# Turned maxima of an attention layer issued from ScalarE's queue instead of SyncE's

## The chip, the core and the metric

The kernel runs on one core of a Trainium2 chip. Its time is device microseconds of one execution, and the figure compared is the median over runs. A profile of one execution gives the duration of every instruction and the queue from which every transfer was issued. The engines are named as the profile names them: PE is TensorE (PEld its weight loads), ACT is ScalarE, DVE is VectorE, POOL is GpSimd, SP is SyncE. An "SPq" row is a transfer being issued by SyncE's queue.

## What is computed

Eight sequences of 512 rows with 512 channels go through a layer norm, attention with 32 heads of 16 channels, a second layer norm and a residual sum, and then through a gated feed-forward part with rounded weights, again between layer norms and with a residual sum. Cut to what matters here:

```python
q, k, v = (split_heads(layernorm(x) @ W + b) for W, b in ((Wq, bq), (Wk, bk), (Wv, bv)))
scores = einsum('bhqd,bhkd->bhqk', q, k) / sqrt(16)
probs  = softmax(scores, axis=-1)              # the maximum of every query row is taken off first
ctx    = einsum('bhqk,bhkd->bhqd', probs, v)
x      = x + layernorm(merge_heads(ctx) @ Wo + bo)
x      = x + layernorm(feed_forward(layernorm(x)))
```

## The kernel before

The first two thirds of the time are the attention pass, a program written out by hand for each engine. It goes through 8 batches (numbered 0 to 7) of 32 steps (0 to 31). A step is one quarter of the keys (128) for one group of four heads, so four steps make a group, and eight groups a batch.

In a step PE does four score products (`score`, line 1224, keys on the partitions, 512 queries along the row), each into one of three PSUM banks. ACT takes each bank through an exponential (line 900), which also frees the bank. PE adds the four probabilities of the step before into the contexts (line 1240). Beside each score product PE does one product of a later group in the other orientation (line 1201), and DVE reduces it to the maximum of each query row (line 1004). What is left of the step are pieces of projections for later (line 1156). The order on PE within a step is: score 0, maximum, score 1, maximum, contexts of the step before, score 2, maximum, score 3, maximum, side pieces. Since there are three banks, score 3 of a step waits for the first exponential of that same step.

The maxima of a query row have to become one row of the score product's right operand, so that they are subtracted inside the product. For that, when the sixteen columns of maxima of a group are complete, PE transposes them (line 1213) at the end of the steps 1, 5, 9, ..., 29. DVE splits the 16 x 128 result into a high and a low half in `max_parts` (lines 1020 and 1022; the second adds one to the semaphore `rot_free`). Then `max_rows` issues two small transfers that lay these rows into `q_stack`. The first score product of that group, three steps on (steps 4, 8, ...), waits for both to land (semaphore `m_in`).

Before the change `max_rows` is issued by SP. SP's queue is in order and also carries, for each group, the nine transfers that fill the stacks (zeros, three of queries, three of keys; `fill`, lines 473, 479 and 485, which wait for PE and POOL), the moving about of denominators and contexts (`denominators_even`, `contexts_together`), the rows of x and y, and the feed-forward weights. In step 1, 5, ... the wait in `max_rows` stands behind those.

ACT's program in a step is: in some steps a copy of transposed x (`turned_high`, line 829) or of a projection (`side_high`); then the four exponentials, with a logarithm, an inverse exponential or a refinement of the denominators between them in some steps (`invert`, `invert_back`, `refine`); then in some steps a copy of the contexts or a layer norm of 128 rows (`normalise`, line 833). The rows of x are normalised behind the exponentials of steps 8, 9, 13 and 15, and PE transposes them (line 1209) ahead of the scores of steps 11, 12, 14 and 16. The rows of y are normalised behind those of steps 22 to 25, in batches 1 to 7.

Of the kernel before, what the change touches and what calls it, by code (L numbers as in the profile page):

```python
# [26 lines left out]
P = 128  # L27
# [20 lines left out]
PARTS = 2  # L48
# [91 lines left out]
def attention_pass(nc, ctx, block, ident, x, Wq, bq, Wk, bk, Wv, bv, Wo, bo, ffn_weights, ffn_scales, middle):  # L140
# [10 lines left out]
    B, S, H = x.shape  # L151
    T = S // P
    KC = H // P
    G = NH // GH
# [52 lines left out]
    q_st = sb("q_stack", [P, SETS * 2, S], F16)  # L207
# [10 lines left out]
    max_part = sb("max_parts", [GH * T, 2, PARTS, P], F16)  # L218
# [171 lines left out]
    def slots(g):  # L390
        s = g % SETS
        return slice(s * 2, s * 2 + 2)
# [40 lines left out]
    def _(sp):  # L433
# [58 lines left out]
        def max_rows(n, g):  # L492

            sp.wait_ge(rot_free, rot_at[("t", g), n] + 1)
            for r in range(PARTS):
                sp.dma_start(q_st[3 + 4 * r:P:64, slots(g), :], max_part[:, g % 2, r, :]).then_inc(m_in[g % 2], 16)
# [49 lines left out]
        def turn(b, last):  # L546
            for n in range(STEPS):
                if n % T == 0:
                    later, g = divmod(n // T + SETS - 1, G)
                    if b + later < B:  # L550
                        if b * STEPS + n:
                            sp.wait_ge(st_full, GH * (b * STEPS + n))
                        fill(b + later, g)
                if n % 8 == 5 and not last:
                    denominators_even(b * O + n // 8)
                if n % 8 == 1 and b * O + n // 8 and not (last and n > 1):
                    contexts_together(b * O + n // 8 - 1)
                if n % T == 1:
                    later, g = divmod(n // T + 1, G)
                    if b + later < B:  # L560
                        max_rows(b + later, g)
                if n % 8 == 1 and last and n > 1:
                    contexts_together(b * O + n // 8 - 1)
                if n % 8 == 5 and last:
                    denominators_even(b * O + n // 8)
                if n == 6 and b:
                    load_residual(b, 0)
                    load_residual(b, 1)
                if n == (26 if last else 25) and b:
                    load_residual(b, 2)  # L570
                    load_residual(b, 3)
                    send_rows(b, 0)
                    send_rows(b, 1)
                if n == 31 and b and not last:
                    send_rows(b, 2)
                    send_rows(b, 3)
                j = job_at(STORE_AT, b, n)
                if j is not None:
                    sp.wait_ge(quant, j + 1)
                    sp.dma_start(jobs[j][1], w_out).then_inc(quant_out, 16)  # L580
                    if j + 2 < len(jobs):
                        load_raw(j + 2)
                if n == LOAD_AT and last:

                    sp.wait_ge(side_free, side_at[("k", KC - 1), b] + 1)
                    sp.wait_ge(rot_free, rot_at[("x", T - 1), b] + 1)
                    sp.wait_ge(rows_out, T * 16)
                    sp.dma_start(ffn.x_rows[:], middle[1].rearrange("(t p) h -> p t h", p=P)).then_inc(ffn.x_in, 16)
                    sp.wait_ge(quant_out, len(jobs) * 16)
                if n == LOAD_AT + 4 and last:  # L590
                    gate_s, up_s, down_s = ffn_scales
                    sp.dma_start(ffn.gs_in[:], gate_s.rearrange("(f p) -> p f", p=P), allow_slow_non_contiguous=True).then_inc(ffn.s_in, 16)
                    sp.dma_start(ffn.us_in[:], up_s.rearrange("(f p) -> p f", p=P), allow_slow_non_contiguous=True).then_inc(ffn.s_in, 16)
                    sp.dma_start(ffn.ds_rows[:], down_s.partition_broadcast(P)).then_inc(ffn.s_in, 16)
                if last and LOAD_AT < n <= LOAD_AT + 2 * KC:
                    which, c = divmod(n - LOAD_AT - 1, KC)
                    name = ("gate", "up")[which]
                    rows, dst = ((gate_d, ffn.gate_q), (up_d, ffn.up_q))[which]
                    sp.dma_start(dst[:, c, :], rows[c * P:c * P + P, :]).then_inc(ffn.w_in[name], 16)
                if last and DOWN_AT <= n < DOWN_AT + DOWN_PARTS:  # L600
                    part = ffn.F // DOWN_PARTS
                    blocks = slice((n - DOWN_AT) * part, (n - DOWN_AT) * part + part)
                    sp.dma_start(ffn.down_in[:, blocks, :], down_d.rearrange("(f p) h -> p f h", p=P)[:, blocks, :]).then_inc(ffn.w_in["down"], 16)
                if n == 18 and b + 2 < B:
                    sp.wait_ge(rot_full, rot_at[("x", T - 1), b + 1] + 1)
                    load_x(b + 2)
# [173 lines left out]
    def _(act):  # L780
# [3 lines left out]
        def squares(n):  # L784
            i = "qkvo".index(n)
            src = raw_w[n][:].rearrange("p c n -> p (c n)")
            act.wait_ge(w_in[n], 128 if n == "o" else 16)
            if n in "qk":
                src = src.rearrange("p (a u e d) -> p a e d u", u=2, e=2, d=D)
                dst = (squares_q, squares_k)[i][:].rearrange("p c n -> p (c n)").rearrange("p (a e d u) -> p a e d u", u=2, e=2, d=D)  # L790
            else:
                if n == "o":
                    act.wait_ge(squared, i)
                dst = squares_vo[:].rearrange("p c n -> p (c n)")
            act.activation(dst, src, ACT.Square, accum_out=w_sums[:, i:i + 1]).then_inc(squared, 1)
# [61 lines left out]
        def invert_back(k):  # L857
            act.wait_ge(den_ln, k + 1)
            act.activation(rec[:], rec[:], ACT.Exp, scale=-1.0).then_inc(den_rec, 1)  # L859

        def refine(k, o):

            act.wait_ge(den_one, k + 1)
            act.activation(den[:, o % 2, :], den[:, o % 2, :], ACT.Identity, bias=two[:], scale=-1.0).then_inc(den_two, 1)

        squares("q")
        weight_high("q")
        squares("k")
# [17 lines left out]
        def turn(b, last):  # L886
            for n in range(STEPS):
                g, c = divmod(n, T)
                before = side_end(b, n - 1)
                if n in XT_AT and not last:  # L890
                    turned_high(b + 1, XT_AT.index(n))
                if before:
                    side_high(before[1], before[0], side_at[before])
                inverted = {2: b * O - 1, 12 if last else 10: b * O, 20: b * O + 1, 28 if last else 26: b * O + 2}.get(n, -1)
                turned = {2: b * O - 1, 12 if last else 10: b * O, 21: b * O + 1, 28 if last else 26: b * O + 2}.get(n, -1)
                refined = {3: b * O - 1, 13: b * O, 22: b * O + 1, 29 if last else 27: b * O + 2}.get(n, -1)
                act.wait_ge(pv_done, PV0 + b * STEPS + n - 1)
                for j in range(GH):
                    act.wait_ge(st_full, b * (GH * STEPS) + GH * n + j + 1)
                    act.activation(probs[:, n % 2, j, :], work[(b * (GH * STEPS) + GH * n + j) % RING][:], ACT.Exp, scale=float(D) ** -0.5).then_inc(p_full, 1)  # L900
                    if j == 1 and inverted >= 0:
                        invert(inverted, inverted % O)
                    if j == 1 and refined >= 0:
                        refine(refined, refined % O)
                    if j == 3 and turned >= 0:
                        invert_back(turned)
                if n % 8 == 0 and b * O + n // 8:
                    contexts_odd(b * O + n // 8 - 1)
                if n % 8 == 4:
                    contexts_even(b, n // 8)  # L910
                if n in X_NORM_AT and not last:
                    normalise("in", x_rows, xn_ready, b + 1, X_NORM_AT.index(n))
                if 22 <= n < 22 + T and b:
                    normalise("out", y, yn_ready, b - 1, n - 22)
                if last and n >= STEPS - T:
                    p = rot_at[("f", n - STEPS + T), b]
                    toks = slice((n - STEPS + T) * P, (n - STEPS + T) * P + P)
                    act.wait_ge(rot_full, p + 1)
                    act.mul(ffn.xT_h[:, 0, :, toks], rot[p % RING][:].rearrange("p (c t) -> p c t", c=KC), XS).then_inc(ffn.xTh, 1)
# [730 lines left out]
```

## Time and profile before

| | |
|---|---|
| median of 3 runs | 1544.12 us (1543.81 to 1544.7) |
| the profiled execution | 1542.6 us, of which the span from the first to the last instruction is 1540.6 us |
| PE busy | 1474.7 us, 96% of the span |
| DVE busy | 1020.3 us, 66% |
| ACT busy | 905.8 us, 59% |
| POOL busy | 788.7 us, 51% |

The busy times are sums over the whole span, the feed-forward part included. Issuing a transfer, waiting for a semaphore and branching are not counted as busy. All times below in the rows count from the start of the span.

### The profile page before, as it was taken

Reading aid. Unit: us, or ns where it says so; the run is one execution under the profiler, and the core shown is the slowest. Engines: PE = TensorE matmul, PEld = TensorE weight load, DVE = VectorE, ACT = ScalarE, POOL = GpSimd, SP = SyncE. Lnnn points to the kernel's source line nnn. Section 1 sums busy time; section 2 is a strip of 40 time slices with the busy share of each in tenths; the row PEclk is TensorE's granted clock in tenths of the full one; section 3 lists DMA queues with packets and bytes.
Section 4 is the critical chain, followed back from the end, with each engine's and each line's share of the span. In section 5 each row is a group of like instructions: output and inputs, shape, how many; then the busy total and the mean of one; then the engine's idle time right before and its main releaser. Section 6 shows DMA issues by size and latency. Waiting matters only on the chain.

```text
span 1540.6 us, 23407 instructions
## 1 busy us (share of the span) xinstructions
PE 1474.7 (96%) x8304; PEld 565.9 (37%) x8304; DVE 1020.3 (66%) x1817; ACT 905.8 (59%) x1642; POOL 788.7 (51%) x783
## 2 busy tenths in 40 slices
PE   5999999999999999999999999899999999999995
PEld 2222222222222222222222222255555555555553
DVE  5888878778888788788788788542543525345243
ACT  5577778877877877877877877822222222222221
POOL 3364756776676675676776743543323323233232
PEclk9999999999999999999999999999999999999998
DMA  6233233333333332332332325402011110102010
GB/s 170 71 78 89 53 89 86 94 83 90 93 90 84 95 91 82 97 87 78 104 80 63 97 68 157 122 22 96 28 55 62 49 55 28 56 29 84 25 55 28
DMA packets 95532, 118.00 MB, mean 77 GB/s; under 512 B 23988, under 2 KB 54708, under 8 KB 95412
## 3 DMA queue, kind: packets, MB, share of 16 engines
q1 hardware_dynamic: 95416, 116.51, 26.7%
q8 instruction: 66, 1.08, 0.3%
q14 instruction: 50, 0.41, 0.1%
HBM read 52.45 MB, written 21.50 MB: 48 GB/s over the span
## 4 chain that ended last, share of the span: by engine, by line
PE 84%; DVE 5%; ACT 4%; DMA 2%; issue 2%; SPq 2%; POOL 1%; DVEq 0%; ACTq 0%; POOLq 0%
PE ring L1585 22%; PE side L1156 18%; PE contexts L1240 14%; PE down_sums L1599 11%; PE scores L1224 10%; PE maxima_scores L1201 6%; DVE maxima L1004 2%; ACT probs L900 2%; DMA q_stack<-max_parts 1%; PE maxima_scores L1209 1%; PE ring L1567 1%; PE down_sums L1156 1%; ACT x_rows L833 1%; DMA probs<-in_L_attn_Wq 0%; SPq L479 0%
## 5 line engine op out<-in xcount | busy, mean ns | idle before, releaser
L1004 DVE TENSOR_REDUCE maxima<-maxima_scores 128x1 f32<-128x512 f32 x1024 | 652.1, 681 | 121.0 <-PE maxima_scores L1201 116.1
L900 ACT ACTIVATE probs<-scores 128x512 f32<-128x512 f32 x1024 | 553.2, 600 | 161.2 <-PE scores L1224 157.5
L1224 PE MATMUL scores<-q_stack,k_stack 64*128 64x512 f16 x1024 | 314.1, 382 | 16.0 <-DMA q_stack<-max_parts 12.1
L1435 POOL TENSOR_TENSOR fuse_low<-fuse,fuse_high 128x512 fp32r<-128x512 f32 x96 | 137.8, 1436 | 360.4 <-ACT fuse_high L1463 360.4
L1201 PE MATMUL maxima_scores<-k_stack,q_stack 64*128 64x512 f16 x1024 | 315.2, 383 | 4.8 <-DMA k_stack<-qkT 2.6
L1240 PE MATMUL contexts<-probs,v_around_ones 128*32 128x512 f32 x2048 | 272.7, 604 | 3.8 <-ACT ctx_raw L840 1.7
L1525 DVE SCALAR_TENSOR_TENSOR fuse<-ring,up_scale,gate 128x512 f32<-128x512 f32 x96 | 72.0, 750 | 302.2 <-PE ring L1585 289.6
L1463 ACT CAST fuse_high<-fuse 128x512 fp32r<-128x512 f32 x96 | 59.4, 619 | 258.7 <-PE down_sums L1599 234.9
L1224 PEld LDWEIGHTS scores<-q_stack,k_stack 64*128 64x128 f16 x1024 | 61.5, 94 | 332.7 <-ACT probs L900 245.7
L1599 PE MATMUL down_sums<-down_q,fuse_high 128*128 128x512 f32 x380 | 164.7, 433 | 0.0
L1599 PE MATMUL down_sums<-down_q,fuse_low 128*128 128x512 f32 x380 | 148.9, 392 | 0.0
L1585 PE MATMUL ring<-xT_high_ffn,gate_q 128*128 128x512 f16 x384 | 146.5, 382 | 2.4 <-DVE xT_low_ffn L1013 2.4
L1585 PE MATMUL ring<-xT_high_ffn,up_q 128*128 128x512 f16 x384 | 145.5, 379 | 0.0
L1585 PE MATMUL ring<-xT_low_ffn,up_q 128*128 128x512 f16 x384 | 145.5, 379 | 0.0
L1585 PE MATMUL ring<-xT_low_ffn,gate_q 128*128 128x512 f16 x384 | 145.5, 379 | 0.0
L1457 ACT ACTIVATE gate<-ring,gate_scale 128x512 f32<-128x512 f32 x96 | 66.0, 687 | 102.6 <-PE ring L1585 102.6
L689 POOL TENSOR_SCALAR channel_shift_bits<-channel_shift_bits 128x512 f32<-128x512 f32 x36 | 69.5, 1931 | 77.4 <-DVE channel_shift_bits L1129 75.7
L671 POOL TENSOR_TENSOR denominators<-denominators,reciprocals 128x512 f32<-128x512 f32 x32 | 40.8, 1275 | 121.6 <-ACT reciprocals L859 121.6
L713 POOL CAST qkT<-qk_sum 128x512 f16<-128x512 f32 x64 | 39.1, 612 | 88.4 <-ACT qk_sum L823 51.8
L1240 PEld LDWEIGHTS contexts<-probs,v_around_ones 128*32 128x32 f32 x2048 | 40.4, 107 | 108.3 <-issue 100.5
L1599 PEld LDWEIGHTS down_sums<-down_q,fuse_high 128*128 128x128 f32 x380 | 71.5, 188 | 21.2
L715 POOL TENSOR_TENSOR qkT<-qk_sum,qkT 128x512 f16<-128x512 f32 x64 | 75.0, 1172 | 5.1
(228 smaller groups left out, 2173.4 us busy)
## 6 DMA issues: line engine op xcount, KB each, us to landing
q_stack<-qkT SPq DMA_DIRECT2D x192, 64.0 KB, 2.0
k_stack<-qkT SPq DMA_DIRECT2D x192, 64.0 KB, 2.0
x_rows<-in_L_attn_hidden_states SPq DMA_DIRECT2D x8, 1024.0 KB, 5.4
x_residual<-in_L_attn_hidden_states SPq DMA_DIRECT2D x32, 256.0 KB, 3.0
middle_rows<-y SPq DMA_DIRECT2D x32, 256.0 KB, 3.3
x_rows_ffn<-middle_rows SPq DMA_DIRECT2D x8, 1024.0 KB, 5.6
x_residual_ffn<-middle_rows SPq DMA_DIRECT2D x8, 1024.0 KB, 7.8
out_rows<-y_ffn SPq DMA_DIRECT2D x32, 256.0 KB, 2.2
```

Of the source, the lines that this page charges most:

```text
L689: pool.tensor_scalar(w_magic, w_magic, 2.0 ** -6, 1.5 * 2.0 ** 20, ALU.max, ALU.mult).then_inc(magic, 1)
L715: pool.tensor_tensor(qkT[:, part + 1, :], qk_sum[:], qkT[:, part, :], ALU.subtract).then_inc(qk_l, 1)
L900: act.activation(probs[:, n % 2, j, :], work[(b * (GH * STEPS) + GH * n + j) % RING][:], ACT.Exp, scale=float(D) ** -0.5).then_inc(p_full, 1)
L1004: dve.tensor_reduce(maxima[:, g % 2, at:at + 1], bank[:], AX.X, ALU.max).then_inc(rot_free, 1)
L1156: mm = pe.matmul(out, left[a], right[c], start=first and i == 0, stop=last and i == 2)
L1201: mm = pe.matmul(bank[:], q_st[half, s, qc * P:qc * P + P], k_st[half, s, :], start=True, stop=True)
L1224: mm = pe.matmul(work[i % RING][:], k_st[half, s, c * P:c * P + P], q_st[half, s, :], start=True, stop=True)
L1240: mm = pe.matmul(cps[32 * j:32 * j + 32, :], v_one[:, b % 2, c, g // 2 * GH + j, pair, :].rearrange("p e d -> p (e d)"), probs[:, n % 2, j ...
L1435: pool.tensor_tensor(fuse_l[:, f % 2, :], fuse[:, f % 2, :], fuse_h[:, f % 2, :].bitcast(F32), ALU.subtract).then_inc(fl, 1)
L1525: dve.scalar_tensor_tensor(fuse[:, f % 2, :], ring[:, f % 2, 1, :], us[:, f:f + 1], gate[:, f % 2, :], ALU.mult, ALU.mult).then_inc(fused, 1)
L1585: mm = pe.matmul(ring[:, f % 2, w, :], weight[:, c, f * P:f * P + P], part[:, b % 2, c, :], start=(c == 0 and i == 0), stop=(c == KC - 1 a ...
L1599: mm = pe.matmul(acc[:, t, :], part[:, f % 2, toks], down_q[:, f, :], start=(f == 0 and i == 0), stop=(f == F - 1 and i == 1))
```

## The change

`max_rows`, the wait for `rot_free` and the two transfers behind it, is taken out of SP's program in the steps 1, 5, ..., 29 and put into ACT's, behind the fourth exponential (`j == 3`) of the same step, and behind the inverse exponential where step 21 has one. The very first call, for group 0 of batch 0, stays with SP. What is transferred, the semaphores and all other programs stay as they were.

```diff
@@ SP, turn(b, last)
                 if n % 8 == 1 and b * O + n // 8 and not (last and n > 1):
                     contexts_together(b * O + n // 8 - 1)
-                if n % T == 1:
-                    later, g = divmod(n // T + 1, G)
-                    if b + later < B:
-                        max_rows(b + later, g)
                 if n % 8 == 1 and last and n > 1:
                     contexts_together(b * O + n // 8 - 1)
@@ ACT
+        def max_rows(n, g):
+
+            act.wait_ge(rot_free, rot_at[("t", g), n] + 1)
+            for r in range(PARTS):
+                act.dma_start(q_st[3 + 4 * r:P:64, slots(g), :], max_part[:, g % 2, r, :]).then_inc(m_in[g % 2], 16)
+
@@ ACT, turn(b, last)
                     if j == 3 and turned >= 0:
                         invert_back(turned)
+                    if j == 3 and n % T == 1:
+                        later, of = divmod(n // T + 1, G)
+                        if b + later < B:
+                            max_rows(b + later, of)
```

## Rows read from the trace of the kernel before

**Rows 1.** Page, busy time: engine, us (share), instructions.
```profile
PE 1474.7 (96%) x8304; PEld 565.9 (37%) x8304; DVE 1020.3 (66%) x1817; ACT 905.8 (59%) x1642; POOL 788.7 (51%) x783
```

**Rows 2.** Page, chain that ended last, by engine.
```profile
PE 84%; DVE 5%; ACT 4%; DMA 2%; issue 2%; SPq 2%; POOL 1%; DVEq 0%; ACTq 0%; POOLq 0%
```

**Rows 3.** Windows: steps 1 to 4 of batch 3, then steps 5 to 8.
```profile
core 0: us, PE busy (x) PEld busy (x) DVE busy (x) ACT busy (x) POOL busy (x), PEclk, DMA share, GB/s
414.50:428.50 14.00, 14.00 (x91) 3.65 (x91) 12.35 (x22) 11.81 (x24) 11.00 (x9) 1.00 0.32 81
428.50:442.50 14.00, 12.63 (x84) 3.14 (x83) 11.25 (x21) 8.39 (x17) 12.83 (x20) 1.00 0.24 65
```

**Rows 4.** Waits, whole span: waiter <- releaser: total us, times, longest.
```profile
PE scores L1224 <- DMA q_stack<-max_parts: 12.1, 11, 2.0
PEld scores L1224 <- DMA q_stack<-max_parts: 20.6, 17, 2.5
```

**Rows 5.** Transfer issues by line: ns min/median/max, first and last start.
```profile
L496 SPq DMA_DIRECT2D q_stack<-max_parts x128: 540/557/588, 51.5 to 972.7; - x128
L485 SPq DMA_DIRECT2D k_stack<-qkT x192: 526/597/1604, 33.4 to 945.1; - x192
```

**Rows 6.** Timeline, batch 3, steps 5 and 6, four engines: start, us, engine, line.
```profile
430.46 1.09 ACT L900 ACTIVATE probs<-scores 128x512 f32<-128x512 f32 x2
432.08 0.39 PE L1224 MATMUL scores<-q_stack,k_stack 64*128 64x512 f16 x1
432.50 0.28 DVE L1022 SCALAR_TENSOR_TENSOR max_parts<-maxima_scores,max_parts 16x128 f16<-16x128 f32 x1
432.57 1.08 ACT L900 ACTIVATE probs<-scores 128x512 f32<-128x512 f32 x2 [1.02 <-PE scores L1224]
433.85 0.38 PE L1224 MATMUL scores<-q_stack,k_stack 64*128 64x512 f16 x1
438.18 1.16 SPq L496 DMA_DIRECT2D q_stack<-max_parts  x2
```

**Rows 7.** Chain that ended last, end of step 7 of batch 3: start, us.
```profile
438.79 1.64 DMA q_stack<-max_parts
```

**Rows 8.** Timeline, batch 3, an exponential and the score behind it, step 11.
```profile
452.91 1.09 ACT L900 ACTIVATE probs<-scores 128x512 f32<-128x512 f32 x2
453.57 0.39 PE L1224 MATMUL scores<-q_stack,k_stack 64*128 64x512 f16 x1
```

**Rows 9.** Timeline, batch 3, steps 9 and 10.
```profile
447.15 0.87 ACT L833 ACTIVATE x_rows<-x_rows,offset_in,rstd_in 128x512 f32<-128x512 f32 x1
448.16 0.28 DVE L1022 SCALAR_TENSOR_TENSOR max_parts<-maxima_scores,max_parts 16x128 f16<-16x128 f32 x1
449.51 0.38 PE L1224 MATMUL scores<-q_stack,k_stack 64*128 64x512 f16 x1
```

**Rows 10.** Timeline, batch 3, steps 13 and 14.
```profile
462.71 0.83 ACT L833 ACTIVATE x_rows<-x_rows,offset_in,rstd_in 128x512 f32<-128x512 f32 x1
463.68 0.63 PE L1209 MATMUL maxima_scores<-ident,x_rows 128*128 128x128 f32 x4 [0.34 <-ACT x_rows L833]
463.69 0.28 DVE L1022 SCALAR_TENSOR_TENSOR max_parts<-maxima_scores,max_parts 16x128 f16<-16x128 f32 x1
463.99 1.16 SPq L496 DMA_DIRECT2D q_stack<-max_parts  x2
```

**Rows 11.** Timeline, batch 3, steps 2 and 3.
```profile
418.56 1.08 ACT L900 ACTIVATE probs<-scores 128x512 f32<-128x512 f32 x2 [1.02 <-PE scores L1224]
422.34 1.08 ACT L900 ACTIVATE probs<-scores 128x512 f32<-128x512 f32 x2
423.32 0.38 PE L1224 MATMUL scores<-q_stack,k_stack 64*128 64x512 f16 x1
```

**Rows 12.** Window, batch 3, from step 2's first exponential into step 3.
```profile
418.56:424.99 6.43, 6.43 (x42) 1.66 (x40) 6.18 (x11) 6.43 (x12) 3.97 (x5) 1.00 0.34 90
```

**Rows 13.** Waits from 945 to 985 us, end of batch 7.
```profile
PEld scores L1224 <- ACT probs L900: 13.9, 21, 1.1
```

## The prediction

> **What bounds the kernel now.** I read the page first, for the engine that sets the end. PE is busy for 1474.7 of 1540.6 us, ACT for 905.8 [rows 1], and the chain that ended last runs through PE for 84% [rows 2]. The windows show what that means in the attention pass. Steps 1 to 4 of batch 3 take 14.00 us and PE is busy for all of them, at full granted clock. ACT is busy for 11.81 of the same 14.00, so it has 2.2 us to spare in four steps, and no more [rows 3]. The next four steps take about as long plus a hole: PE is busy for 12.63 of 14.00. Then I read the waits, for what makes the hole. PE waits 12.1 us in all, eleven times, for the transfer of the turned maxima, and its weight loads see the same for 20.6 us, seventeen times [rows 4]. The timeline of steps 5 to 8 shows where it comes from: DVE has the rows ready at 432.78, SP issues them only at 438.18, 5.4 us later, because its queue is in order and stands in front of key rows that POOL has not made [rows 6]. They land at 440.43 [rows 7], and PE needed them 1.4 us sooner. So SP is late in some groups and PE pays for that. This is all that the change can win back.
>
> **What it removes.** The 63 calls that move no longer stand behind SP's other work. DVE is ready at 432.78; if the transfers are issued at once and land as they do now, 1.09 us behind the end of their issue (439.34 to 440.43) [rows 6, 7], they are there at about 435.1. PE asks for them in step 8, some 4 us later. The wait is gone in every group. The gain is between 12.1 and 20.6 us [rows 4]. I take 13: the larger sum counts the usual lead of a weight load in each of its waits, and the smaller leaves out six short ones. SP itself gets 63 pairs of issues back, 1.16 us each [rows 6], and the waits ahead of them. I count that at nothing: what SP can then do sooner is hidden by the lead with which it fills the stacks, three groups ahead. Without that lead the 1.16 us would be gained again in each group that waits, 17 x 1.16 = 20 us at most.
>
> **What it adds.** The issues themselves are not free: each took 557 ns of SP's queue, 540 at least and 588 at most [rows 5], a pair 1.16 us from the first start to the last end [rows 6, 10]. ACT's queue is in order too. Behind the wait stand the next step's first exponential and everything after it. The trace shows no transfer issued by ACT. From below I bound its cost at nothing, as if only the wait counted; from above at 1.16 us and another 0.60 of one SP issue in between [rows 5]. I take 1.16, the same instruction on the other queue.
>
> *A plain group (steps 5, 17, 29 and, as a base, 1 and 21).* ACT ends its fourth exponential at 431.55 and has nothing to do until 432.57 [rows 6]. DVE's second half is done at 432.78, so ACT now waits past the time at which it would start. An issue begins 0.02 to 0.03 us behind DVE (463.97 to 463.99 [rows 10]): 432.81. Both issues are out at 433.97. An exponential starts 0.10 us after what it waits for (PE's score ends at 432.47, the exponential starts at 432.57 [rows 6]), so I give ACT 0.10 to start again: 434.07, not 432.57, a delay of 1.50 us. The exponential takes 0.60 and PE's fourth score starts 0.06 behind it (452.91 + 0.60 = 453.51, then 453.57 [rows 8]): 434.73. Today that score starts at 433.85 [rows 6]. The cover is therefore 0.62 us, and the rest, **0.88 us**, PE stands still. It is a loss for good: PE has no slack in these steps [rows 3].
>
> *Steps 9 and 25.* A layer norm of 0.87 us stands behind the fourth exponential and ahead of step 10's first. It runs from 447.15 to 448.02, in the time that ACT has to spare. DVE is ready at 448.44, so now it comes after the issues: 448.47 + 1.16 + 0.10 = 449.73, plus 0.87 less the 0.10 by which neighbours on ACT overlap, so the exponential starts at 450.50 and ends at 451.10. The score comes at 451.16, not 449.51 [rows 9]: **1.65 us**. Step 25 has the same with y, in batches 1 to 7.
>
> *Step 13.* The layer norm behind the exponentials is the one for which PE already waits: PE's transposes of x start at 463.68, 0.14 behind its end [rows 10]. It moves from 462.71 to 463.97 + 0.03 + 1.16 + 0.10 = 465.26, and all of that, **2.55 us**, goes to PE.
>
> *What ACT can't make up.* Where denominators are inverted, ACT works without a pause: of the 6.43 us from 418.56 on, through step 3, it is busy for 6.43 [rows 12]. The 1.50 us are carried along. Step 3's first exponential goes from 422.34 to 423.84 and ends at 424.44, its score would be at 424.50, and PE, itself late by 0.88, is ready at 423.32 + 0.88 = 424.20 [rows 11]: another 0.30 in steps 1, 21 and 25, and 0.20 as an estimate for step 9, 1.1 a batch. In the other groups ACT is idle again by the next step.
>
> **The sum.** A batch with everything: 5 x 0.88 + 2 x 1.65 + 2.55 + 1.1 = 11.35, and six of these (1 to 6) are 68.1. Batch 0 has no y to normalise and no inversion in step 2: 5 x 0.88 + 1.85 + 2.55 + 1.18 = 10.0. Batch 7 has no x to normalise and no call in step 29: 1.18 + 3 x 0.88 = 3.8 for its first four groups. From its step 17 the steps lack the maxima, and PE's loads wait for ACT 21 times in 40 us [rows 13]; ACT sets the pace there and the issues count nearly whole, 3 x 1.2 = 3.6. Together 85.5 us lost, 13 won, **72.5 us slower**. The profiled execution took 1542.6 us, 2.0 of it around its span; it would take 1615.1. The median of the runs shown is 1.5 above it, so the forecast is **1616.6 us**, slower by 4.7%. By the bound of nothing for an issue the same steps give 0 for plain groups, 0.49 in steps 9 and 25 (1.65 less 1.16) and 1.39 in step 13, about 15 us in all, which the 13 won nearly pay.
>
> A rule that speaks for the change: the Trainium skill, "Perfetto Trace Analysis", section "DMA Optimizations", says that where issuing is the bottleneck, spreading transfers over the engines that can issue them may help. SP's lateness in the groups of [rows 4] agrees with its condition. By this rule alone the sum would be the 13 us won; by the rows above it is 72.5 lost.
>
> **Rivals.** *Two queues in each other's way.* ACT's issues take place while SP is issuing other transfers in most groups (SP has contexts to move around step 9, keys around step 5). If the two can't issue at once, ACT's pair takes 0.60 more [rows 5] in most groups: 63 x 0.60 is 38 us, three quarters of that 28. Time 1645 to 1654. For it: single SP issues of the same kind took up to 1.60 against a median of 0.60 [rows 5], so something does hold issues up at times. Against: the 128 issues in question never took more than 0.588. The rule beside it is the Trainium skill, "Perfetto Trace Analysis", section "DMA Instruction — HWDGE (DVE, Sync)": the generator behind two sequencers is locked for one at a time, and the profiled window includes the wait for the lock. No row of this trace has two issuers, so it shows neither. Chance 0.2.
>
> *Not slower: the price on ACT is hidden.* If an issue costs ACT's queue less than 0.14 us, twice that fits in the 0.28 left between the wait's own part (432.81 + 0.10 + 0.60 + 0.06 = 433.57) and the score at 433.85 [rows 6]. Then plain groups lose nothing. Steps 9, 13 and 25 still lose 15 to 20 us over the kernel. With the upper gain of 20.6 that ends at 1539 to 1544, with 13 at 1546 to 1551. For it: nothing but that no row prices ACT's issues. Against: 540 ns, the least of 128 [rows 5]. Chance 0.05.
>
> *The transfers land too late all the same.* Then the 13 us stay: 1630. Against it stand the 4 us between 435.1 and PE's need. Chance 0.03; 0.02 is left for other ways of being slower.
>
> **How the numbers follow.** The forecast has 0.70. Its own range: without the 0.10 for starting again (6.3 us), with 0.54 an issue (2.5), without the carried delay (7.7) and with the upper gain (7.6) it is 24 us lower, 1592. Above, ACT may start again more slowly, 0.3 instead of 0.1, 13 us: 1630. The range for 8 in 10 takes in the first rival up to three quarters of the groups: 1592 to 1645. A measurement of this kernel can tell about 0.2%, 3 us, from no change. Faster 0.02 and within 0.2% 0.03, both from the hidden price; slower 0.95.
>
> **What would show it.** Right: no wait of PE for the turned maxima; in ACT's queue 126 issues of about 0.56 us, starting behind DVE's second half; behind each a wait of PE's scores for ACT's exponential, 0.9 us in plain groups and 1.6 in steps 9 and 25; PE's transposes of x in step 14 some 2.5 us later; steps 2, 6, ... longer, steps 7 and 23 shorter; the feed-forward part as before. The first rival would show issues of 0.8 us and more on ACT or longer ones on SP; the second, issues of under 0.14 us. It would be wrong if ACT's next exponential could pass the waiting issue, if the granted clock fell in the new holes, or if later steps gave time back because ACT, late, no longer makes PE wait elsewhere.

## The result, and the profile after

| | before | after |
|---|---|---|
| median of 4 runs | 1544.41 us (1543.81 to 1548.31) | 1617.59 us (1614.08 to 1619.8) |
| ratio | 1 | 1.0466 [1.0438, 1.0494] |
| the profiled execution | 1542.6 us, span 1540.6 | 1619.31 us, span 1617.3 |

The change made the kernel 73.2 us slower; 72.5 were forecast. The two profiled spans differ by 76.7 us. The starts of the first score of every step, step by step, put 73.5 of these into the attention steps, 1.5 ahead of the first of them, and 1.7 into all that comes later. Three executions of the kernels below were far longer than the rest (8074.77 us with the wait alone, 2418.33 us one step later, 1856.38 us of the kernel before), and the ratios leave them out. Lines of the changed file stand six further on behind its line 866: the exponentials are now L902, the scores L1230, the turned maxima's two halves L1026 and L1028, the transposes of x L1215; the layer norm is L829, and the moved issue is L866.

The page of the kernel after: busy time by engine, then the chain that ended last, by engine (shares of the span).

```profile
PE 1501.0 (93%) x8304; PEld 573.2 (35%) x8304; DVE 1028.0 (64%) x1817; ACT 900.9 (56%) x1642; POOL 789.0 (49%) x783
...
PE 75%; ACT 6%; DVE 6%; SPq 4%; POOL 3%; issue 3%; DMA 2%; ACTq 1%; DVEq 0%; POOLq 0%
```

Against [rows 1, 2] PE has lost 9 points of the chain, which are spread over ACT, SP's queue, POOL and DVE. ACT is no busier than it was (900.9 against 905.8 us). What has changed is what ACT waits for.

The waits of the kernel after, whole span: waiter, releaser, total us, times, longest.

```profile
PEld scores L1230 <- ACT probs L902: 260.2, 369, 1.7
...
ACT probs L902 <- DVE maxima L1010: 61.2, 26, 2.5
...
PE scores L1230 <- ACT probs L902: 49.1, 68, 1.4
...
PE maxima_scores L1215 <- ACT x_rows L829: 23.3, 14, 3.0
```

The third and fourth of these waits in the kernel before.

```profile
PE scores L1224 <- ACT probs L900: 2.8, 9, 0.7
...
PE maxima_scores L1209 <- ACT x_rows L833: 4.1, 12, 0.3
```

The second line of the kernel after shows, 26 times, the wait that the change put into ACT's queue. It is booked to DVE's reduction, which ran last before, though the semaphore waited for is that of L1028. The third and fourth are what PE pays: 72.4 us, against 6.9 before. The wait for the turned maxima of [rows 4] is gone altogether: the purpose of the change was reached.

The windows of the kernel after, steps 1 to 4 of batch 3, then steps 5 to 8 (columns as in [rows 3]).

```profile
444.85:459.83 14.98, 14.35 (x90) 3.80 (x90) 12.37 (x22) 11.69 (x24) 10.56 (x9) 1.00 0.29 74
459.83:474.64 14.81, 14.18 (x90) 3.74 (x91) 12.81 (x23) 9.73 (x20) 13.71 (x21) 1.00 0.32 92
```

The first four steps were without a hole in [rows 3]. They are now 0.98 us longer and have one of 0.63. In the next four the hole of step 7 has gone and another has come, in step 6.

The timeline of the kernel after, batch 3, steps 5 and 6, as in [rows 6].

```profile
461.79 1.09 ACT L902 ACTIVATE probs<-scores 128x512 f32<-128x512 f32 x2
463.83 0.28 DVE L1028 SCALAR_TENSOR_TENSOR max_parts<-maxima_scores,max_parts 16x128 f16<-16x128 f32 x1
464.14 1.07 ACTq L866 DMA_DIRECT2D q_stack<-max_parts  x2
464.95 0.39 PE L1230 MATMUL scores<-q_stack,k_stack 64*128 64x512 f16 x1
465.32 1.57 ACT L902 ACTIVATE probs<-scores 128x512 f32<-128x512 f32 x3 [2.44 <-DVE maxima L1010]
465.97 0.39 PE L1230 MATMUL scores<-q_stack,k_stack 64*128 64x512 f16 x1 [0.63 <-ACT probs L902]
```

ACT has finished its fourth exponential at 462.88 and stands still for 2.44 us. DVE ends at 464.11; the pair of issues starts 0.03 later and takes 1.07. The exponential starts 0.11 behind that, and PE's fourth score 0.65 behind the exponential's start. PE's scores are 0.23 apart when nothing holds them (463.42 and 463.65), so this one was due at 465.18: 0.79 us lost. The row says 0.63 of idle time because the last 0.16 of a product's 0.39 is booked as busy when nothing follows it. That is one reason why PE's busy time rose by 26 us without more work; the other is the stretches at a lower clock that are shown below.

The moved issue in the kernel after, then one that stayed on SP: ns least, median, most.

```profile
L866 ACTq DMA_DIRECT2D q_stack<-max_parts x126: 512/518/1121, 67.1 to 1046.5; - x126
...
L485 SPq DMA_DIRECT2D k_stack<-qkT x192: 526/597/1750, 34.0 to 1015.5; - x192
```

The same transfers took SP a median of 557 ns [rows 5] and take ACT 518. Of the 126, 15 took over 560 ns, and together these are 1.2 us above 560. SP's own issues kept their median, but not their sum: the 945 others that SP has in the attention steps took 574 us in all, and 551 us in before.

The timeline of the kernel after, batch 3, end of step 13 and start of step 14, as in [rows 10].

```profile
495.28 0.27 PE L1219 MATMUL maxima_scores<-ident,maxima 128*16 128x128 f32 x1
495.90 0.28 DVE L1028 SCALAR_TENSOR_TENSOR max_parts<-maxima_scores,max_parts 16x128 f16<-16x128 f32 x1
496.21 1.07 ACTq L866 DMA_DIRECT2D q_stack<-max_parts  x2
497.33 0.81 ACT L829 ACTIVATE x_rows<-x_rows,offset_in,rstd_in 128x512 f32<-128x512 f32 x1 [2.27 <-issue]
498.29 1.08 PE L1215 MATMUL maxima_scores<-ident,x_rows 128*128 128x128 f32 x4 [2.73 <-ACT x_rows L829]
499.31 0.60 PE L1230 MATMUL scores<-q_stack,k_stack 64*128 64x512 f16 x1
```

Three windows of the same stretch: the hole, what follows it, and the rest of step 14 (columns as in [rows 3]; the last but two is the granted clock).

```profile
495.50:498.20 2.70, 0.05 (x1) 0.00 (x0) 0.56 (x3) 0.81 (x1) 0.00 (x0) 0.99 0.46 119
498.20:501.60 3.40, 3.31 (x16) 1.04 (x16) 1.56 (x3) 1.68 (x3) 0.00 (x0) 0.51 0.00 0
501.60:503.80 2.20, 2.20 (x14) 0.62 (x10) 1.78 (x4) 1.09 (x2) 0.00 (x0) 1.00 0.00 0
```

The hole ahead of the transposes was 0.34 us [rows 10] and is 2.73. Behind it the granted clock stands at 0.51 for 3.4 us, the level of 1.2 GHz in place of 2.4: the four transposes take 1.08 us instead of 0.63, a score 0.60 instead of 0.39. Such a stretch follows step 13 in six of the seven batches that have this hole. In the seventh, batch 4, step 14 is as long as before; in the six it is 0.72 to 2.06 us longer, 8.6 us together. In before the only such stretch of the attention pass is in step 0 of batch 0, where the kernel after has one too. The kernel after has one more, in step 23 of batch 7.

### The profile page after: what moved, and what is told of

Read it like the earlier page. It is cut to its first block, busy times and chain, and to the rows that moved or that the text cites. A ratio compares the mean times of both kernels' runs of the same rounds, so it can differ in the third digit from the quotient of the medians.

```text
span 1617.3 us, 23406 instructions
## 1 busy us (share of the span) xinstructions
PE 1501.0 (93%) x8304; PEld 573.2 (35%) x8304; DVE 1028.0 (64%) x1817; ACT 900.9 (56%) x1642; POOL 789.0 (49%) x783
## 3 DMA queue, kind: packets, MB, share of 16 engines
q8 instruction: 66, 1.08, 0.3%
## 4 chain that ended last, share of the span: by engine, by line
PE 75%; ACT 6%; DVE 6%; SPq 4%; POOL 3%; issue 3%; DMA 2%; ACTq 1%; DVEq 0%; POOLq 0%
PE ring L1591 21%; PE side L1162 16%; PE down_sums L1605 11%; PE contexts L1246 11%; PE scores L1230 9%; PE maxima_scores L1207 4%; ACT probs L902 4%; DVE maxima L1010 3%; ACTq L866 1%; PE maxima_scores L1215 1%; SPq L485 1%; DMA denominators<-ctx_odd_groups 1%; SPq L479 1%; SPq L522 1%; PE ring L1573 1%
## 5 line engine op out<-in xcount | busy, mean ns | idle before, releaser
L902 ACT ACTIVATE probs<-scores 128x512 f32<-128x512 f32 x1024 | 550.7, 604 | 199.5 <-PE scores L1230 134.4
L1230 PE MATMUL scores<-q_stack,k_stack 64*128 64x512 f16 x1024 | 330.5, 387 | 50.6 <-ACT probs L902 49.1
L1207 PE MATMUL maxima_scores<-k_stack,q_stack 64*128 64x512 f16 x1024 | 331.5, 388 | 3.7 <-DMA k_stack<-qkT 2.2
L1246 PE MATMUL contexts<-probs,v_around_ones 128*32 128x512 f32 x2048 | 278.2, 616 | 4.2 <-ACT ctx_raw L836 1.7
L1230 PEld LDWEIGHTS scores<-q_stack,k_stack 64*128 64x128 f16 x1024 | 66.7, 94 | 394.8 <-ACT probs L902 260.2
```

Source lines behind the costliest of these rows:

```text
L1207: mm = pe.matmul(bank[:], q_st[half, s, qc * P:qc * P + P], k_st[half, s, :], start=True, stop=True)
L1230: mm = pe.matmul(work[i % RING][:], k_st[half, s, c * P:c * P + P], q_st[half, s, :], start=True, stop=True)
L1246: mm = pe.matmul(cps[32 * j:32 * j + 32, :], v_one[:, b % 2, c, g // 2 * GH + j, pair, :].rearrange("p e d -> p (e d)"), probs[:, n % 2, j ...
```

## The experiments

The chain that had to be taken apart: ACT waits for DVE at a bad place, then pays for two issues, and what stands behind both (the next exponential, in some steps a layer norm) comes late. My theory was that these add up only beyond the 0.62 us of cover, that step 13 and the order ahead of the layer norm are a large part, and that the 13 us of gain are real and could be kept elsewhere. The rivals: the issue by itself is the price, or the two queues hold each other up, or SP's lateness was never worth anything. "After minus before" below is always by the starts of the steps' first scores, in the profiled executions, as a mean over batches 1 to 6 unless a batch is named.

| kernel | median us | ratio to before, on the same chip |
|---|---|---|
| wait alone | 1561.62 | 1.0117 [1.0096, 1.0137] |
| issue alone | 1552.17 | 1.0052 [1.0038, 1.0067] |
| after, step 13 back on SP | 1590.81 | 1.0295 [1.028, 1.031] |
| after, behind the layer norm | 1588.58 | 1.0277 [1.026, 1.0294] |
| ACT, one step later | 1543.84 | 0.9995 [0.9984, 1.0005] |
| SP, maxima ahead of the fill | 1653.37 | 1.0704 [1.0687, 1.0721] |
| one step later, and denominators of step 5 on ACT | 1537.25 | 0.9952 [0.9938, 0.9965] |
| denominators of step 5 on ACT, maxima on SP | 1534.85 | 0.9933 [0.9918, 0.9948] |

**The wait alone.** The kernel before, in which ACT waits at the new place and SP issues as ever.

```diff
                     if j == 3 and turned >= 0:
                         invert_back(turned)
+                    if j == 3 and n % T == 1:
+                        later, of = divmod(n // T + 1, G)
+                        if b + later < B:
+                            act.wait_ge(rot_free, rot_at[("t", of), b + later] + 1)
```

> The kernel before with one thing added: ACT waits for DVE's second half at the place of the change, and issues nothing (SP still issues, as late as before). My theory: plain groups lose nothing (the exponential would start 0.13 us behind DVE and the score has cover for it), steps 9 and 25 lose 0.5, step 13 1.3 to 1.4; 15 us in all, 1557 to 1562. Rival (the issues are the whole price): no change, 1544. Rival (the wait is the whole price): 1600 or more.

Measured 1561.62 us, 17.4 above before, as expected. The rows come from one further run of the same kernel:

> The kernel with ACT's wait alone a second time, for its rows: in steps 2, 6, 18, 22 and 30 no change of PE's step against the kernel before, in step 13 1.3 to 1.4 us more and up to 0.5 in steps 10 and 26; about 1560.

It took 1561.62 us. The timeline of this kernel, batch 3: ACT in step 6, then DVE, ACT and PE at the end of step 13.

```profile
440.32 1.08 ACT L900 ACTIVATE probs<-scores 128x512 f32<-128x512 f32 x2 [1.27 <-DVE max_parts L1026]
...
471.84 0.28 DVE L1026 SCALAR_TENSOR_TENSOR max_parts<-maxima_scores,max_parts 16x128 f16<-16x128 f32 x1
...
472.15 0.81 ACT L833 ACTIVATE x_rows<-x_rows,offset_in,rstd_in 128x512 f32<-128x512 f32 x1 [1.16 <-DVE max_parts L1026]
...
473.11 0.63 PE L1213 MATMUL maxima_scores<-ident,x_rows 128*128 128x128 f32 x4 [1.62 <-ACT x_rows L833]
```

Steps 10 and 26 are 0.33 us longer and step 13 1.28; steps 2, 6, 18, 22 and 30 have not changed. In a plain group the exponential starts 0.25 us later than in before and PE does not feel it. The prediction's bound of nothing for an issue gave 0, 0.49 and 1.39 for these. The hole of 1.62 in step 13 did not lower the clock here: the transposes took 0.63. But two other stretches at 1.2 GHz, in step 16 of batch 0 and step 8 of batch 4, cost 0.67 and 1.51 us, so 2.2 of the 18.1 us by which the attention steps grew in this profile are the clock's, and no part of the expectation.

**The issue alone.** The kernel before, in which ACT also issues two transfers of the same shape (zeros into a spare tile, results unused) at the same place in batches 0 to 6, with no wait that holds it. SP's maxima stay.

```diff
+        def other(k):
+            if k > 1:
+                act.wait_ge(o_in[k % 2], k // 2 * MAXROWS)
+            for r in range(PARTS):
+                lo = 3 + 4 * (k % 2 * 2 + r)
+                act.dma_start(other_rows[lo:P:64, :, :], zeros[0:16, 0, 0:128]).then_inc(o_in[k % 2], 16)
...
+                    if j == 3 and n % T == 1 and not last:
+                        other(b * G + n // T)
```

> The kernel before with two transfers of the same shape issued by ACT at the place of the change in batches 0 to 6, from a tile of zeros into a spare one, without a wait that holds anything up (their own semaphore of two groups before is long full). My theory: the issues run while the third and fourth exponential do, PE loses only where a layer norm stands behind them (0.5 in step 13): 1544 to 1550. Rival (ACT pays the issues whole): 56 x 1.04 less the cover of 0.6, 1570 to 1600. If two issuing queues get in each other's way, SP's issues grow above their 0.59.

Measured 1552.17 us, 7.9 above before and a little more than expected. The timeline of this kernel, batch 3, end of step 5 and step 6.

```profile
434.13 0.52 ACTq L872 DMA_DIRECT2D spare_high<-zeros  x1
434.39 0.59 ACT L908 ACTIVATE probs<-scores 128x512 f32<-128x512 f32 x1
434.68 0.52 ACTq L872 DMA_DIRECT2D spare_high<-zeros  x1
436.01 1.09 ACT L908 ACTIVATE probs<-scores 128x512 f32<-128x512 f32 x2 [1.02 <-PE scores L1236]
```

The durations of this issue, least, median and most, in ns.

```profile
L872 ACTq DMA_DIRECT2D spare_high<-zeros x112: 508/518/1121, 65.5 to 886.3; - x112
```

The first issue goes out while the exponential ahead of it has not yet run, the second during it. The next exponential then starts when PE's score lets it, 1.02 us of idle time as in [rows 6]. So a pair of issues with nothing to wait for costs a plain group nothing, and 0.26 to 0.55 us in step 13, where the layer norm stands behind it. Steps 11 and 23 have small losses, and one stretch of half clock adds 1.57 us in step 8 of batch 4. Of the 7.3 us by which the attention steps grew in this profile these are most; the median's 7.9 is not explained in full.

So the wait is worth 17 and the issue 8 (in 56 of the 63 places), each with 1.6 to 2.2 us of low clock in it, while both in a row cost some 85 (73.5 in the attention steps, and 11 that steps 7 and 31 give back). In a plain group each fits under the 0.62 us of cover by itself, and the two together don't: the exponential of step 6 then starts 1.90 us into the step, where it was 0.49 [rows 6], so it is 1.4 us late, 0.8 beyond the cover.

**Step 13 back on SP.**

```diff
@@ SP
+                if n == 13:
+                    later, g = divmod(n // T + 1, G)
+                    if b + later < B:
+                        max_rows(b + later, g)
@@ ACT
-                    if j == 3 and n % T == 1:
+                    if j == 3 and n % T == 1 and n != 13:
```

> The changed kernel, but the call of step 13 stands in SP's queue again (seven calls). My theory: the 18.0 us that step 13 lost in seven batches come back, and the 8.6 us that step 14 lost as well, since I put those down to the granted clock that falls to half behind the hole of step 13: 1589 to 1594, with no stretch at half clock left near steps 13 and 14. Rival (the clock falls for another reason, or step 14 loses by itself): 1597 to 1602.

Measured 1590.81 us, 26.8 below after (the kernel before differs by 0.8 between the two chips). The windows of this kernel, steps 13 and 14 of batch 3 (columns as in [rows 3]).

```profile
478.37:482.92 4.55, 4.21 (x28) 1.40 (x29) 3.71 (x8) 3.37 (x6) 1.93 (x3) 1.00 0.20 44
482.92:486.72 3.80, 3.80 (x23) 0.98 (x23) 3.07 (x6) 2.66 (x5) 0.00 (x0) 1.00 0.37 104
```

Both steps are as long as before, in all seven batches, and the clock is full. Seven calls out of 63 thus carried 36% of the loss: 18.0 us in step 13 itself, as forecast, and the 8.6 of step 14, which the prediction had at nothing. With the hole the low clock left too.

**Behind the layer norm.** After, with ACT's wait and issues moved behind the layer norm of the same step.

```diff
                 if 22 <= n < 22 + T and b:
                     normalise("out", y, yn_ready, b - 1, n - 22)
+                if n % T == 1:
+                    later, of = divmod(n // T + 1, G)
+                    if b + later < B:
+                        max_rows(b + later, of)
```

> The changed kernel with ACT's wait and issues put behind the layer norm that stands in the same step (it matters in steps 9, 13, 25 and where contexts are copied; plain groups are as in the change). My theory: steps 9 and 25 fall from 1.46 to the plain 0.8, step 13 from 2.6 to 0.3 to 0.8, and step 14 keeps its clock: 1582 to 1590. Rival (the order on ACT does not matter, ACT's time does): 1612 to 1620.

Measured 1588.58 us, 29.0 below after. The timeline of this kernel, ACT, batch 3, step 13 and the start of step 14.

```profile
481.40 0.83 ACT L829 ACTIVATE x_rows<-x_rows,offset_in,rstd_in 128x512 f32<-128x512 f32 x1
482.69 1.07 ACTq L866 DMA_DIRECT2D q_stack<-max_parts  x2
483.80 0.60 ACT L825 ACTIVATE xT_high<-maxima_scores 128x512 f16<-128x512 f32 x1 [1.58 <-PE maxima_scores L1207]
```

The layer norm runs in the time in which ACT would have stood at the wait. Step 13 is back to its length, 14 is 0.82 us longer, 10 and 26 are 0.87 and 0.86: every group is now a plain one. The rest of the loss comes from these.

**One step later.** The change, but behind the fourth exponential of steps 2, 6, 10, ..., when DVE has long been done. The first score that needs the rows is two steps away.

```diff
-                    if j == 3 and n % T == 1:
+                    if j == 3 and n % T == 2:
```

> The same two issues on ACT, one step later (behind the fourth exponential of steps 2, 6, 10, ...). DVE's rows have then been ready for two microseconds, so ACT does not wait; only the issues are left. My theory (what costs is that ACT waits for DVE and issues only then, and all behind it is late): the issue runs while ACT's last exponential does, PE loses next to nothing (0 to 5 us in all, most where ACT has no pause), the 13 us of waiting won back stay: 1531 to 1537. Rival (ACT pays 126 x 0.52 = 65 us for the issues wherever they stand): 1590 to 1600.

Measured 1543.84 us: no change from before, and my expectation of a gain missed. (The profiled execution took 1540.98 us, and in it the attention steps are 3.4 us shorter.) The price in the steps behind the calls is gone, and so it was the place that cost, not ACT. But most of the gain went too. Step 7 is 1.64 us shorter and 23 by 0.34, while step 11 is 0.90 longer and 19 by 0.39. The timeline, SP and ACT around steps 9 and 10 of batch 3: first the kernel before, whose steps 9 and 10 start at 443.94 and 447.74.

```profile
445.66 2.49 SPq L522 DMA_DIRECT2D denominators<-ctx_odd_groups  x4
449.57 0.63 ACT L855 ACTIVATE reciprocals<-denominators 128x512 f32<-128x512 f32 x1 [0.26 <-issue]
```

Then this kernel, whose steps 9 and 10 start at 439.85 and 443.66.

```profile
442.24 2.70 SPq L522 DMA_DIRECT2D denominators<-ctx_odd_groups  x4
446.36 0.63 ACT L851 ACTIVATE reciprocals<-denominators 128x512 f32<-128x512 f32 x1 [1.13 <-issue]
```

The logarithm of step 10 needs denominators that SP moves in step 9. PE and ACT are now earlier, SP less so: its four issues start 2.39 us behind the step's start instead of 1.72, and take 0.21 longer. The logarithm comes 2.70 us into step 10 instead of 1.83, and ACT's exponentials of step 11 wait behind it. So SP's queue sets the pace from step 4 to step 11. Taking two of its issues away moves the wait on instead of ending it.

Step 19 is another matter. PE waits for the turned maxima again, in step 20 of four batches and in step 24 of batch 7 (columns as in [rows 4]):

```profile
PE scores L1230 <- DMA q_stack<-max_parts: 4.8, 5, 2.0
```

In batch 4 the second of the two transfers was issued at 596.72 and landed 5.04 us later, against 1.64 in [rows 7]; SP had issued a load of the rows of x at 596.06. So one step later is also, in some groups, too late. That the load held the small transfer up is likely, but no run isolates it.

**On SP, ahead of the fill.** All issues on SP, but the maxima of a group ahead of the nine transfers that fill the stacks. These move from step 0, 4, ... into step 1, 5, ... .

```diff
-                if n % T == 0:
-                    later, g = divmod(n // T + SETS - 1, G)
...
+                if n % T == 1:
+                    later, g = divmod(n // T + SETS - 1, G)
+                    if b + later < B:
+                        if b * STEPS + n - 1:
+                            sp.wait_ge(st_full, GH * (b * STEPS + n - 1))
+                        fill(b + later, g)
```

> The kernel before, everything on SP, but the turned maxima are put ahead of the nine stack transfers of that group (the fill moves from step 0, 4, ... behind the maxima of step 1, 5, ...). My theory (SP's lateness was order in one queue, and nothing else of SP's queue was on the path): the 13 us are won with no price, 1530 to 1534. Rival (the stacks are then filled too late for PE's maxima): PE waits for q_stack or k_stack instead, 1544 or more.

Measured 1653.37 us. I expected a gain and got the largest loss of all. The rival named there had the time right, and that the stacks are filled too late, but not who waits: PE's own waits for the stacks are 9.2 us for `k_stack` and 0.4 for `q_stack`. The waits of this kernel, columns as in [rows 4].

```profile
POOL qkT L713 <- DMA k_stack<-qkT: 204.4, 31, 24.9
```

Its timeline, SP, POOL and ACT, in steps 10 and 11 of batch 3 (step 10 starts at 481.52, step 11 at 485.43).

```profile
482.83 1.14 SPq L496 DMA_DIRECT2D q_stack<-max_parts  x2
...
486.50 1.88 SPq L485 DMA_DIRECT2D k_stack<-qkT  x3
...
489.93 0.61 POOL L713 CAST qkT<-qk_sum 128x512 f16<-128x512 f32 x1 [10.46 <-DMA k_stack<-qkT]
...
491.87 0.78 ACT L823 ACTIVATE qk_sum<-side,bias_qk,channel_factors_read 128x512 f32<-128x512 f32 x1 [5.74 <-POOL qkT L715]
```

The same wait was 36.6 us in before. POOL may not write its next keys before the fill has read the last ones. The fill now stands behind the denominators and contexts of step 9, POOL waits 10.46 us, ACT's copy of a projection waits 5.74 for POOL, and the exponentials stand behind the copy: step 11 is 7.6 us longer (with a stretch at 1.2 GHz behind this hole in every batch), step 5 3.3. The order that SP had was needed; what could be taken out of it was something else.

**One step later, with four denominators' transfers on ACT.** What SP issues ahead of the maxima in step 5 are four transfers of denominators, as the timeline of the kernel before shows for batch 3:

```profile
435.67 2.47 SPq L515 DMA_DIRECT2D denominators<-ctx_raw  x4
```

ACT issues these too, behind the fourth exponential of step 5, in batches 0 to 6.

```diff
-                if n % 8 == 5 and not last:
+                if n % 8 == 5 and n != 5 and not last:
                     denominators_even(b * O + n // 8)
...
+                    if j == 3 and n == 5 and not last:
+                        denominators_even(b * O)
```

> The maxima one step later on ACT as in the run before that did so, and besides the four transfers of denominators of step 5 issued by ACT behind the fourth exponential of step 5 (batches 0 to 6), where their wait is long over. Theory now: in steps 4 to 11 PE goes at the pace of SP's queue; the 1.4 to 2.0 us that step 7 won were given back in step 11 (0.7 to 1.5), where ACT's logarithm waits for denominators that SP sends 0.9 us later relative to PE. With four issues of 0.6 us less in that stretch step 11 keeps its time and loses some of the 0.5 that it has today: 1527 to 1535. Rival (step 11 is slow by ACT's own work): 1540 to 1546.

Measured 1537.25 us, faster by 0.48%, slightly less than expected. Step 11 is now 0.20 us shorter than before instead of 0.90 longer, which confirms the reading of the two logarithms. Step 6 pays 0.44 for ACT's four issues; step 7 keeps its 1.64.

**The denominators alone.** The maxima on SP as before, and only these four transfers on ACT.

> The kernel before, the turned maxima on SP in their old place; only the four transfers of denominators of step 5 are issued by ACT (batches 0 to 6). They stood right ahead of the maxima in SP's queue, so the maxima go 2.4 us sooner and step 7's hole of 1.4 to 2.0 us closes without the maxima on ACT. Theory (SP's queue sets the pace of steps 4 to 11): 1528 to 1536. Rival (only the maxima's place counts, and ACT pays for four issues): 1544 to 1552.

Measured 1534.85 us, faster than before by 0.67% and the best of all. The timeline of this kernel, batch 3, ACT and SP in steps 5 and 6.

```profile
428.92 0.52 ACTq L874 DMA_DIRECT2D denominators<-ctx_raw  x1
429.46 2.11 ACTq L874 DMA_DIRECT2D denominators<-ctx_raw  x3
431.68 2.06 ACT L910 ACTIVATE probs<-scores 128x512 f32<-128x512 f32 x4 [1.95 <-PE scores L1236]
...
433.84 1.14 SPq L496 DMA_DIRECT2D q_stack<-max_parts  x2
```

The durations of ACT's issue in this kernel, least, median and most, in ns.

```profile
L874 ACTq DMA_DIRECT2D denominators<-ctx_raw x28: 514/612/1497, 79.5 to 782.9; - x28
```

Step 5 starts at 426.68 here and at 428.50 in before. SP issues the maxima 7.16 us into it, not 9.68 [rows 6]: 2.52 sooner, about the time of the four issues that it lost. Step 7 is 1.63 us shorter, step 11 by 0.20, step 6 longer by 0.31. It took no change of the maxima at all to win most of what the change was to win, 9.7 us of the 13.

## Why the prediction was right and where it was not

The forecast of 1616.6 us is 1.0 below the measured median, within the range and with the sign that had 0.95. That it is so near is luck: step by step, misses of both signs met in the sum. The 8.6 us of step 14, which had no price, stand against 4.7 us by which carried delay and gain were forecast too high, and 2.4 in steps 9 and 25. By terms, in us over the kernel:

| term | predicted | measured |
|---|---|---|
| plain groups, batches 0 to 6 (steps 2, 6, 18, 22, 30) | 30.8 | 30.4 |
| steps 9 and 25, batches 0 to 6 (felt in 10 and 26) | 22.3 | 19.9 |
| step 13 | 17.9 | 18.0 |
| carried delay and gain (3, 7, 11, 23, 27, 31) | 7.1 - 13 = -5.9 | -10.6 |
| batch 7 | 7.4 | 6.6 |
| step 14 | 0 | 8.6 |
| steps 0 and 17 of batch 0 | 0 | 0.6 |
| sum | 72.5 | 73.5 |

**What bounds the kernel, and the mechanism: right.** The waiting issue holds ACT's in-order queue; nothing passes it. ACT is late by the wait, the pair and 0.11, and PE pays what is beyond the cover. The rows of steps 5 and 6 after follow the prediction's instants with one shift: 0.03 behind DVE, 1.07 instead of 1.16, 0.11 instead of 0.10, then exponential and score. The wait alone gave 0, 0.33 and 1.28 in the three kinds of step where the bound of nothing gave 0, 0.49 and 1.39.

**The price of an issue: mis-sized.** I took SP's 557 ns; ACT pays 518, and a pair takes 1.07 to 1.08 instead of 1.16. A plain group is then 0.80 and not 0.88, a step 9 or 25 is 1.46 and not 1.65, a step 13 at full clock 2.4 and not 2.55. Steps 2, 18 and 22 of some batches came out above 0.80 (their means are 0.82, 0.91 and 0.84), which hid this in the sum of the plain groups: in most of these the pair took 1.12 to 1.21 us, and once 1.67.

**What ACT can't make up: mis-sized.** The carried 0.30 of steps 1 and 25 measured 0.18 in most batches (felt in 3 and 27), the 0.20 of step 9 is 0.07 (in 11), and step 21's does not show apart from a gain in the same step.

**The gain: about right, for a reason I had only half.** Step 7 gave 10.4 and step 31 0.9; 13 was the forecast, and most of what is missing lies in steps 3, 11 and 23, where gains and carried delays meet. The reading of what made SP late was half of it: behind the keys, for which the prediction has SP stand, came four issues of denominators, 2.47 of the 5.4 us, and moving these alone closed the hole. And "what SP can then do sooner is hidden" was the wrong picture. One step later, where ACT pays nothing, more than half of the gain of step 7 was eaten by step 11: SP's queue paces these steps. In the changed kernel PE is late enough for SP to keep up, so the gain of step 7 shows there as if it were free; this is argued from step 11, which there has its length of before within 0.13 us, and no run isolates it.

**The step that was missing: the clock.** The prediction names a fall of the granted clock only as a way to be wrong and gives it no price. It fell behind the hole of 2.73 us in step 13, in six batches of seven, and cost 8.6 us in step 14, and more in step 13's own transposes where these ran at 1.2 GHz: 2.84 to 3.13 us in three batches, against 2.04 to 2.40 in the other four. So the 18.0 us of step 13, which look like the forecast, have some of the clock in them. With step 13's call back on SP, step 14 lost nothing. One such stretch cost 1.57 us where it stood alone, in step 8 of batch 4 of the kernel with the issue alone.

**The rivals.** Two queues in each other's way, 0.2: its price on ACT is out. It asked for issues of 0.8 us and more there. The Trainium skill, "Perfetto Trace Analysis", section "DMA Instruction — HWDGE (DVE, Sync)", says that the generator is locked for one sequencer at a time; what ACT's rows show of that is small, 15 of 126 issues above 560 ns and 1.2 us in all. The rival's other sign, longer issues on SP, is there in small too: of the 23 us by which SP's other issues grew, 15 are in the 114 that overlap one of ACT's. What PE pays for these no run isolates. The price hidden on ACT, 0.05: out for this place, since 518 ns is far above the 0.14 it needed. It holds for another one, as the issue alone shows, where nothing is waited for first. Transfers still too late: out, no such wait is left.

**The rule on spreading.** The prediction cited "DMA Optimizations" of the same page for the change. The denominators alone bear it out: SP's issues set the pace of steps 4 to 11, and four of them on ACT gave 0.67%. What the rows add is that the second queue must not be made to wait. The Trainium skill, "DMA: Bandwidth & Descriptors", section "Issuing engines are not separate DMA queues", says that issuing from several engines saves the sequencer's time alone; the trace agrees: the maxima in this last kernel leave SP 2.52 us sooner, for four issues of 2.47.

## What to carry to other kernels

An issue with a wait ahead of it costs the engine that holds it the wait, the issue and everything queued behind both; count these together against the engine's cover, since each alone may fit and both may not. Move an issue to the place on the second queue where its semaphore has already been raised, behind what others wait for, and move the issues that stand in front of the late one before the late one itself. When a queue in order is relieved and nothing is won, look for the next transfer of that queue that something waits for.

## What was not expected of the hardware

- The same kind of transfer (16 rows of `max_parts`) took ACT's queue 518 ns at the median and SP's 557.
- An issue on ACT doesn't wait for the exponential ahead of it: in the kernel with the issue alone one started at 434.13, ahead of an exponential that stands in front of it in the program and started at 434.39.
- Behind a pause of PE of 2.73 us the granted clock was 0.51 for 3.4 us and then 1.00; behind the pauses of 0.63 and 1.28 us in steps 6 and 10 of batch 3 it stayed at 1.00. The length of the pause doesn't decide it alone: in batch 4 no such stretch follows the pause of 2.74 us, and with the wait alone one follows a pause of 1.55 us ahead of step 16 of batch 0, which the same pause of the kernel before does not bring.
